# Last sequence of a fused two-layer tower: the four output blocks of its expert layer in four banks, the pairs of experts taken one after another

### What is the reference?

```python
rh = jax.nn.relu(features @ router_w1 + router_b1)
expert_logits = jax.nn.softmax(rh @ router_w2 + router_b2, axis=-1)
top_w, top_i = jax.lax.top_k(expert_logits, TOP_K)          # TOP_K = 2, E = 6, D = H = 64
routing_weights = jax.nn.softmax(top_w, axis=-1)
h1 = jax.nn.relu(jnp.einsum('bsd,edh->bseh', features, expert_w1) + expert_b1)
h2 = jax.nn.relu(jnp.einsum('bseh,ehf->bsef', h1, expert_w2) + expert_b2)
expert_out = jnp.einsum('bsef,efo->bseo', h2, expert_w3) + expert_b3
sel = jnp.take_along_axis(expert_out, top_i[:, :, :, None], axis=2)
h = h + jnp.sum(sel * routing_weights[..., None], axis=2)
```

### Which lines change?

Layer 3 of the last sequence gets a step of its own (`ol@3.p`, one for each pair). Its four blocks write to four attention banks (`m_pair[0]`, `m_pair[1]`, `s_bank[0]`, `c_bank`). The four bias products come first, then all four blocks' products of pair 0, of pair 1, of pair 2, each pair after a wait for its own ScalarE move. `osum` adds up in `s_bank[1]`, no longer in `c_bank`. The step tables of all five engines are new, for all sequences; their last entries are shown.

```diff
-    a.activation(out_sb[b % 2][:, k], c_bank[:, 0:D], ACT.Copy).then_inc(last_copied.sem, 1)
+    a.activation(out_sb[b % 2][:, k], s_bank[1][:, 0:D], ACT.Copy).then_inc(last_copied.sem, 1)
...
-    v.tensor_tensor(o_tmp[k % 2][:], bank("o", b, k)[:, 0:E1 * D].rearrange("p (e d) -> p e d", e=E1),
+    v.tensor_tensor(o_tmp[k % 2][:], (last_bank if b == LAST else partial(bank, "o"))(b, k)[:, 0:E1 * D].rearrange("p (e d) -> p e d", e=E1),
...
+            def last_bank(b, k):
+                return (m_pair[:, 0, :], m_pair[:, 1, :], s_bank[0], c_bank)[k]
...
-                                               in0=bank("o", b, n)[:, e * D:(e + 1) * D], scalar=r_gate[:, n, e:e + 1],
+                                               in0=last_bank(b, n)[:, e * D:(e + 1) * D], scalar=r_gate[:, n, e:e + 1],
...
+            def third_layer_last(b, p):
+
+                if p == 0:
+                    pe.wait_ge(max_ready.sem, max_ready.at(b, BLOCKS - 1))
+                    pe.wait_ge(probs_ready.sem, probs_ready.at(b, BLOCKS - 1))
+                    pe.wait_ge(contexts_in.sem, contexts_in.at(b, PAIRS - 1))
+                    for n in range(NB):
+                        t_.matmul(last_bank(b, n)[:, 0:E1 * D], ones_rows[:], bias_rows[:, R_3:R_G], start=True, stop=False,
+                                  skip_group_check=True)
+                pe.wait_ge(layer2_in.sem, layer2_in.at(b, p))
+                for n in range(NB):
+                    last = product(last_bank(b, n)[:, columns(p)], [(e2_t[:, p, columns(n)],
+                                                                     e3_crossed[:] if p == CROSSED else e3_w[:, p, :])], start=False)
+                    if p == EP - 1:
+                        last.then_inc(experts1_ready.sem, 1)
...
-                t_.matmul(c_bank[:, 0:D], id32[:], h3[b % 2][:, k], start=True, stop=False, skip_group_check=True)
+                t_.matmul(s_bank[1][:, 0:D], id32[:], h3[b % 2][:, k], start=True, stop=False, skip_group_check=True)
...
 PE_STEPS, the end of the table:
-e2@2.0 e2@2.2 warm@2.14 o@2.0 xt4@3 o@2.1 rh@3 o@2.2 e1@3.0 e1@3.1 rl@3 e1@3.2 o@2.3 e2@3.0 e2@3.2 warm@2.9 o@3.0 o@3.1
-o@3.2 o@3.3 osum@3.1
+e2@2.0 e2@2.2 warm@2.12
+o@2.0 xt4@3 o@2.1 rh@3 o@2.2 e1@3.0 e1@3.1 o@2.3 rl@3 e1@3.2 e2@3.0 e2@3.2 ol@3.0 ol@3.1 ol@3.2 osum@3.1
...
 ACT_STEPS, the end:
-e2@2.0 e2@2.1 e2@2.2 xt4@3 rh@3 e1@3.0 e1@3.1 e1@3.2 router_exp@3 e2@3.0 e2@3.1 e2@3.2 second_exp@3 out@3.1 store_last@3
+e2@2.2 xt4@3 rh@3 e1@3.0 e1@3.1 e1@3.2 router_exp@3 e2@3.0 second_exp@3 e2@3.1 e2@3.2 out@3.1 store_last@3
...
 DVE_STEPS, the end:
-centre4@3 route_end@2 parts4@3 o@2.0 o@2.1 o@2.2 rl@3 o@2.3 route@3 route_end@3 o@3.0 o@3.1 o_last@3
+o@2.0 o@2.1 o@2.2 o@2.3 rl@3 route@3 route_end@3 o@3.0 o@3.1 o_last@3
```

More of the change, by code:

```diff
@@ L19 @@
 import struct
+from functools import partial
 from contextlib import ExitStack
@@ L94 @@
 PE_STEPS = """
[L95 to L119, removed]
@@ L120 @@
-warm@2.18 e2@1.0 o@0.3 warm@2.6 gate@3 y@3.0 xt3@2 y@3.1 zl@2 y@3.2 y@3.3 vl@2 e1@1.2 lg@2.0 lg@2.1 lg@2.2 lg@2.3 e2@1.2 av@2
-warm@2.6 xt3@3 o@1.0 zl@3 vl@3 o@1.1 o@1.2 lg@3.0 xt4@2 lg@3.1 lg@3.2 rh@2 o@1.3 lg@3.3 rl@2 e1@2.0 e1@2.1 av@3 e1@2.2
-e2@2.0 e2@2.2 warm@2.14 o@2.0 xt4@3 o@2.1 rh@3 o@2.2 e1@3.0 e1@3.1 rl@3 e1@3.2 o@2.3 e2@3.0 e2@3.2 warm@2.9 o@3.0 o@3.1
-o@3.2 o@3.3 osum@3.1
+warm@0.27 xq@0 warm@0.2 spread_bn@0 conv@0 warm@0.4 turn_heads@0 warm@0.58 xq@1 turn_head_peaks@0 warm@0.9
+spread_heads@0 warm@0.22 xt1@0 conv@1 warm@0.15 z@0.0 z@0.1 warm@0.2 z@0.2 warm@0.2 max@0.0 max@0.1 warm@1.9 z@0.3
@@ new lines @@
+turn_wo@0 warm@1.5 max@0.2 warm@1.14 max@0.3 warm@1.14 max@0.4 warm@1.16 shift@0.0 warm@1.2 xq@2 warm@1.3 max@0.5
+fold_model@0 warm@1.15 max@0.6 scores@0.0 max@0.7 scores@0.1 ctx@0.0 scores@0.2 ctx@0.1 shift@0.1 max@0.8 scores@0.3
+ctx@0.2 xt1@1 max@0.9 scores@0.4 ctx@0.3 max@0.10 z@1.0 turn_weight_peaks@0 scores@0.5 max@0.11 ctx@0.4
+spread_weights@0 scores@0.6 shift@0.2 z@1.1 ctx@0.5 max@0.12 scores@0.7 z@1.2 z@1.3 max@0.13 scores@0.8 ctx@0.6
+max@0.14 scores@0.9 ctx@0.7 max@0.15 scores@0.10 ctx@0.8 max@1.0 shift@0.3 scores@0.11 max@1.1 ctx@0.9 scores@0.12
@@ new lines @@
+max@1.2 ctx@0.10 scores@0.13 max@1.3 ctx@0.11 scores@0.14 max@1.4 shift@1.0 ctx@0.12 ctx@0.13 max@1.5 scores@0.15
+ctx@0.14 max@1.6 scores@1.0 ctx@0.15 max@1.7 scores@1.1 ctx@1.0 max@1.8 scores@1.2 shift@1.1 vo@0.0 sums@0.0 max@1.9
+scores@1.3 vo@0.1 vo@0.2 scores@1.4 max@1.10 vo@0.3 scores@1.5 max@1.11 ctx@1.1 ctx@1.2 ctx@1.3 max@1.12 scores@1.6
+shift@1.2 conv@2 ctx@1.4 scores@1.7 ctx@1.5 ctx@1.6 scores@1.8 ctx@1.7 xt2@0 scores@1.9 max@1.13 hid@0 ctx@1.8
+max@1.14 xt1@2 ctx@1.9 scores@1.10 xq@3 z@2.0 max@1.15 z@2.1 gate@0 y@0.0 y@0.1 y@0.2 ctx@1.10 shift@1.3 max@2.0
@@ new lines @@
+scores@1.11 y@0.3 max@2.1 scores@1.12 ctx@1.11 max@2.2 scores@1.13 z@2.2 z@2.3 max@2.3 scores@1.14 ctx@1.12 shift@2.0
+scores@1.15 max@2.4 ctx@1.13 ctx@1.14 ctx@1.15 scores@2.0 max@2.5 vo@1.0 scores@2.1 max@2.6 vo@1.1 sums@1.0 scores@2.2
+max@2.7 ctx@2.0 ctx@2.1 max@2.8 shift@2.1 xt3@0 vo@1.2 scores@2.3 max@2.9 vo@1.3 scores@2.4 max@2.10 ctx@2.2
+scores@2.5 max@2.11 ctx@2.3 scores@2.6 max@2.12 conv@3 zl@0 vl@0 shift@2.2 scores@2.7 ctx@2.4 ctx@2.5 scores@2.8
+ctx@2.6 ctx@2.7 max@2.13 scores@2.9 lg@0.0 xt1@3 lg@0.1 max@2.14 scores@2.10 lg@0.2 lg@0.3 z@3.0 ctx@2.8 xt2@1 z@3.1
@@ new lines @@
+scores@2.11 max@2.15 hid@1 av@0 z@3.2 shift@2.3 ctx@2.9 ctx@2.10 max@3.0 gate@1 y@1.0 max@3.1 scores@2.12 ctx@2.11
+max@3.2 scores@2.13 y@1.1 z@3.3 scores@2.14 max@3.3 y@1.2 shift@3.0 max@3.4 scores@2.15 ctx@2.12 ctx@2.13 max@3.5
+ctx@2.14 ctx@2.15 max@3.6 scores@3.0 y@1.3 max@3.7 scores@3.1 ctx@3.0 max@3.8 scores@3.2 ctx@3.1 max@3.9 scores@3.3
+sums@2.0 shift@3.1 vo@2.0 vo@2.1 xt4@0 max@3.10 scores@3.4 vo@2.2 max@3.11 scores@3.5 ctx@3.2 ctx@3.3 max@3.12
+scores@3.6 shift@3.2 rh@0 ctx@3.4 scores@3.7 max@3.13 vo@2.3 xt3@1 scores@3.8 rl@0 zl@1 vl@1 scores@3.9 max@3.14
@@ new lines @@
+ctx@3.5 ctx@3.6 ctx@3.7 max@3.15 scores@3.10 ctx@3.8 ctx@3.9 scores@3.11 shift@3.3 xt2@2 lg@1.0 lg@1.1 ctx@3.10
+ctx@3.11 scores@3.12 lg@1.2 lg@1.3 hid@2 e1@0.0 ctx@3.12 scores@3.13 av@1 gate@2 y@2.0 scores@3.14 y@2.1 scores@3.15
+ctx@3.13 ctx@3.14 ctx@3.15 y@2.2 e1@0.1 vo@3.0 sums@3.0 y@2.3 vo@3.1 e1@0.2 vo@3.2 xt4@1 vo@3.3 e2@0.0 e2@0.2 rh@1
+warm@2.5 o@0.0 e1@1.0 e1@1.1 o@0.1 rl@1 xt2@3 o@0.2 hid@3 warm@2.19 e2@1.0 o@0.3 warm@2.8 gate@3 y@3.0 xt3@2 y@3.1
+zl@2 y@3.2 y@3.3 e1@1.2 lg@2.0 lg@2.1 e2@1.2 vl@2 lg@2.2 lg@2.3 o@1.0 av@2 xt3@3 warm@2.7 zl@3 vl@3 o@1.1 warm@2.7
@@ L124 @@
+o@1.2 lg@3.0 warm@2.7 xt4@2 lg@3.1 lg@3.2 rh@2 o@1.3 lg@3.3 rl@2 e1@2.0 e1@2.1 av@3 e1@2.2 e2@2.0 e2@2.2 warm@2.12
+o@2.0 xt4@3 o@2.1 rh@3 o@2.2 e1@3.0 e1@3.1 o@2.3 rl@3 e1@3.2 e2@3.0 e2@3.2 ol@3.0 ol@3.1 ol@3.2 osum@3.1
 """
@@ L129 @@
 weight_scales@0 max@0.12 max@0.13 max@0.14 max@0.15 max@1.0 max@1.1 max@1.2 max@1.3 max@1.4 max@1.5 max@1.6 max@1.7
-max@1.8 sums@0.0 vo@0.0 max@1.9 vo@0.1 max@1.10 vo@0.2 max@1.11 vo@0.3 max@1.12 moments2@0 conv@2 moments1@2 centre2@0
+max@1.8 sums@0.0 vo@0.0 max@1.9 vo@0.1 max@1.10 vo@0.2 max@1.11 vo@0.3 max@1.12 conv@2 moments2@0 moments1@2 centre2@0
 parts2@0 centre1@2 parts1@2 max@1.13 max@1.14 hid@0 gate@0 max@1.15 causal_scales@0 gate_end@0 y@0.0 y@0.1 max@2.0
-y@0.2 max@2.1 y@0.3 max@2.2 max@2.3 moments3@0 max@2.4 centre3@0 parts3@0 max@2.5 max@2.6 sums@1.0 vo@1.0 max@2.7
@@ L133 @@
[L133 to L141, removed]
-centre4@3 route_end@2 parts4@3 o@2.0 o@2.1 o@2.2 rl@3 o@2.3 route@3 route_end@3 o@3.0 o@3.1 o_last@3
+y@0.2 max@2.1 y@0.3 max@2.2 max@2.3 moments3@0 centre3@0 max@2.4 parts3@0 max@2.5 max@2.6 sums@1.0 vo@1.0 max@2.7
@@ new lines @@
+vo@1.1 max@2.8 vo@1.2 max@2.9 vo@1.3 max@2.10 max@2.11 moments2@1 conv@3 max@2.12 moments1@3 centre1@3 centre2@1 zl@0
+parts1@3 max@2.13 lg@0.0 lg@0.1 parts2@1 lg@0.2 lg@0.3 max@2.14 max@2.15 hid@1 av@0 max@3.0 moments4@0 gate@1 max@3.1
+gate_end@1 y@1.0 max@3.2 y@1.1 max@3.3 y@1.2 max@3.4 centre4@0 max@3.5 max@3.6 parts4@0 max@3.7 y@1.3 max@3.8 sums@2.0
+max@3.9 vo@2.0 vo@2.1 max@3.10 moments3@1 max@3.11 centre3@1 vo@2.2 max@3.12 parts3@1 max@3.13 vo@2.3 rl@0 moments2@2
+max@3.14 centre2@2 parts2@2 max@3.15 zl@1 route@0 lg@1.0 lg@1.1 lg@1.2 lg@1.3 hid@2 av@1 gate@2 gate_end@2 y@2.0
@@ new lines @@
+moments4@1 centre4@1 y@2.1 route_end@0 parts4@1 y@2.2 sums@3.0 vo@3.0 y@2.3 vo@3.1 vo@3.2 vo@3.3 moments3@2 moments2@3
+o@0.0 centre2@3 parts2@3 o@0.1 rl@1 o@0.2 centre3@2 route@1 hid@3 parts3@2 gate@3 o@0.3 gate_end@3 y@3.0 y@3.1 y@3.2
+zl@2 y@3.3 lg@2.0 lg@2.1 moments3@3 lg@2.2 lg@2.3 centre3@3 route_end@1 parts3@3 o@1.0 av@2 moments4@2 zl@3 centre4@2
+parts4@2 o@1.1 o@1.2 lg@3.0 lg@3.1 lg@3.2 o@1.3 lg@3.3 rl@2 route@2 av@3 moments4@3 route_end@2 centre4@3 parts4@3
+o@2.0 o@2.1 o@2.2 o@2.3 rl@3 route@3 route_end@3 o@3.0 o@3.1 o_last@3
@@ L143 @@
 """
 ACT_STEPS = """
[L145 to L148, removed]
+xq@0 bn_rows@0 xq@1 xt1@0 z@0.0 z@0.1 z@0.2 z_whole@0.0 z_whole@0.1 stack@0.0 z@0.3 z_whole@0.2 z_whole@0.3 shift@0.0
@@ L149 @@
```

(41 more changed lines are left out.)

### What did one profiled run look like?

The page is one execution under the profiler, slowest core; times in us unless marked ns, Lnnn a source line. Parts: engine busy times, 40 slices in busy tenths (PEclk is TensorE's granted clock), DMA queues, the critical chain, the costliest instruction groups (busy, mean ns, idle before and its releaser), DMA issues.

```text
span 269.1 us, 5454 instructions; the slowest of 8 cores (267.2 to 269.1 us)
## 1 busy us (share of the span) xinstructions
PE 253.9 (94%) x1872; PEld 124.3 (46%) x1878; DVE 215.7 (80%) x555; ACT 153.3 (57%) x216; POOL 134.9 (50%) x258
## 2 busy tenths in 40 slices
PE   6999899999999999999999999999999979889995
PEld 6866132223523422542363235433546654557665
DVE  5899877666879788879978888884878888997754
ACT  3062578777459749467896365758732582234450
POOL 4439304899860385473303757320178615555552
PEclk9999799999999999999999999999999999999998
DMA  5924500322200130220031022000000000001010
GB/s 115 281 74 117 117 3 2 72 51 60 60 3 0 45 78 1 62 59 2 2 76 41 14 50 60 3 0 4 0 1 5 0 0 2 19 1 22 0 22 19
DMA packets 12040, 10.37 MB, mean 39 GB/s; under 512 B 4398, under 2 KB 11246, under 8 KB 11886
## 3 DMA queue, kind: packets, MB, share of 16 engines
q1 hardware_dynamic: 11410, 9.71, 14.9%
q10 hardware_dynamic: 604, 0.33, 0.6%
HBM read 3.12 MB, written 0.52 MB: 14 GB/s over the span
## 4 chain that ended last, share of the span: by engine, by line
PE 61%; DVE 20%; issue 6%; ACT 5%; POOL 5%; DMA 2%; SPq 1%; DVEq 0%; ACTq 0%
PE g_bank L1435 24%; PE c_bank L1628 18%; PE s_bank L1612 10%; PE m_bank L1435 5%; DVE shift L1219 3%; DMA x_in<-x 2%; DVE shift_wide L1219 2%; DVE part_sum L1247 2%; DVE ln_stats L1149 1%; ACT hid L939 1%; POOL ln_r L767 1%; POOL vo_tmp L791 1%; ACT probs L918 1%; ACT e_t L993 1%; ACT L939 1%
## 5 line engine op out<-in xcount | busy, mean ns | idle before, releaser
L918 ACT ACTIVATE probs<-s_bank,exp_scale 128x1024 f32<-128x1024 f32 x64 | 71.2, 1112 | 36.6 <-PE s_bank L1612 34.3
L1219 DVE TENSOR_REDUCE shift<-m_bank 128x2 f16<-128x1020 f32 x60 | 73.1, 1219 | 20.0 <-PE m_bank L1435 19.3
L1628 PE MATMUL c_bank<-probs,xn 128*64 128x512 f32 (+1 forms) x256 | 65.8, 617 | 0.0
L785 POOL TENSOR_TENSOR z_all<-z_whole,z_all 128x512 f16<-128x512 f32 x16 | 18.7, 1183 | 37.4 <-ACT z_whole L883 37.4
L791 POOL TENSOR_TENSOR y_tmp<-y_tmp 128x256 f32<-128x256 f32 x14 | 10.5, 748 | 40.0 <-DVE y_tmp L1294 39.9
L767 POOL TENSOR_TENSOR ln_r<-ln_var,minus_half 128x4 f32<-128x4 f32 x16 | 17.0, 1063 | 22.0 <-DVE ln_var L1154 21.9
L1628 PEld LDWEIGHTS c_bank<-probs,xn 128*64 128x64 f32 (+1 forms) x256 | 14.6, 136 | 28.3 <-issue 26.3
L1612 PE MATMUL s_bank<-q_both,k_twice 64*128 64x512 f16 x128 | 25.1, 388 | 0.5 <-ACT probs L918 0.3
L1612 PE MATMUL s_bank<-q_shift,k_one 64*128 64x512 f16 x128 | 24.8, 383 | 0.0
L1435 PE MATMUL m_bank<-k_twice,q_both 64*128 64x510 f16 x112 | 21.6, 381 | 0.4 <-DVE shift L1219 0.3
L845 ACT ACTIVATE xt<-g_bank 128x512 f16<-128x512 f16 (+1 forms) x16 | 11.2, 703 | 13.0 <-PE g_bank L1531 10.3
(11 more groups left out here) (259 smaller groups left out, 513.3 us busy)
## 6 DMA issues: line engine op xcount, KB each, us to landing
q_both<-z_all SPq DMA_DIRECT2D x16, 128.0 KB, 2.4
k_twice<-z_all SPq DMA_DIRECT2D x15, 128.0 KB, 2.4
wide<-wide_pack SPq DMA_DIRECT2D x1, 1164.0 KB
x_in<-x SPq DMA_DIRECT2D x4, 256.0 KB, 6.8
q_shift<-z_all SPq DMA_DIRECT2D x16, 64.0 KB, 2.1
k_one<-z_all SPq DMA_DIRECT2D x15, 64.0 KB, 2.0
w_raw<-lin_pack SPq DMA_DIRECT2D x1, 400.0 KB
out<-out_sb SPq DMA_DIRECT2D x3, 96.0 KB
```

What stands on the lines that cost most here:

```text
L785: g.tensor_tensor(z_all[:, k, 1, :], z_whole[k % 2][:], z_all[:, k, 0, :], ALU.subtract).then_inc(heads_lo_in.sem, 1)
L918: a.activation(probs[m % PROBS][:], s_pair[:], ACT.Exp, scale=exp_scale[:, of:of + 1]).then_inc(probs_ready.sem, 1)
L1219: v.tensor_reduce(to, max_banks(b, m)[:, :, 0:T], axis=AX, op=ALU.max, negate=True).then_inc(max_ready.sem, 1)
L1628: last = t_.matmul(c_bank[s * D:(s + 1) * D, :], xn1[b % 2][0:keys, j, :], probs[q % PROBS][0:keys, s, :], start=j == 0, stop=j == NB - 1, ...
```

### What were the times without the change?

| what | value |
|---|---|
| time, median of 3 runs | 270.71 us (270.65 to 270.94) |
| the profiled execution: its own time | 270.79 us |
| the profiled execution: span of the slowest core (core 6) | 269.1 us (all cores 267.2 to 269.1) |
| busy: PE | 253.9 us (94%) |
| busy: DVE | 215.7 us (80%) |
| busy: ACT | 153.3 us (57%) |
| busy: POOL | 134.9 us (50%) |
| chain that ended last, by engine | PE 61%, DVE 20%, issue 6%, ACT 5%, POOL 5% |
| 261.1 to 269.1 us: PE busy, DVE busy | 4.99 us, 4.22 us |
| 215 to 235 us: PE busy, DVE busy | 17.34 us, 17.87 us |

### What happened to the run time?

The edit hardly moved the run time (+0.25%).

The changed kernel takes 271.27 us (median of 12 runs, 270.99 to 271.76) against 270.65 us in the same session: a ratio of 1.0025, with a 95% interval of 1.0016 to 1.0034. It is 0.6 us slower, where 1.5 us faster was forecast. The predicted range ended at 270.5.

What follows compares the result with a forecast made beforehand. The last sequence's end was taken as bound by a serial chain: ScalarE's moves, TensorE's layer 3, VectorE's small operations, stores. Gaining 1.5 us there, with the tables' reordering at zero, gave 269.2 us, range 267.9 to 270.5.

Steps and rivals of the forecast that it cites:

- 1.5 us gained at the end of the last sequence: Last sequence's layer 3: products start earlier, so VectorE's twelve operations end at 265.4 instead of 266.9 us.
- the term at zero: Other stages under the new step tables: same work, only reordered; cost counted as zero, spread about 1 us.
- The biases fit before the first pair is moved (259.9): Last sequence's layer 3: bias products done before ScalarE's first move ends, so pair 0 ends at about 260.8 us.
- the forecast 3.3 us to VectorE's end: VectorE after its first scaling can begin (262.05): two scalings of 0.56 us, then 2.2 us for twelve operations, ending 265.4.
- One pair of four blocks takes about 0.9 us, and VectorE becomes the bound: Layer 3: pairs end at about 260.8, 261.7 and 262.6 us; VectorE's scalings, no longer hidden behind TensorE's blocks, bound.
- TensorE's sum for block 1 and GpSimd's for block 0 end before VectorE does: End of last sequence: both sums finish before VectorE's end at 265.4 us, and the other bank adds nothing.
- The named rival: New order puts TensorE behind VectorE row maxima: two cost 2.4 us, giving about 271.6 us; chance of slower 0.10.

### Why was the prediction wrong?

The forecast was 269.2 us: 1.5 us gained at the end of the last sequence, and nothing for the new step tables.

**The main cause.** The new tables cost about 1.2 us, more than the new layer-3 step gains. The new step alone in the old tables takes 269.91 us against 270.46 (ratio 0.9982). With all new tables but for one early stretch of TensorE's it takes 270.5 against 270.46 (1.0002), and with that stretch too, which is the change, 271.27 against 270.65 (1.0025). The mean spans over all timed runs say the same: 267.2, 267.9 and 268.4 us, and 267.9 before. So about half of the tables' cost lies in that stretch and about half in the rest.

The early stretch puts more ahead of the first thing on TensorE that the attention waits for. Before the transpose of the attention weights' peaks there now stand 58 spare products and the transpose of the next sequence's signs, where 36 spares stood. VectorE's reduction of the peaks starts at 12.76 instead of 10.98 us in the mean of the cores, up to 13.74, and the first exponential follows 16.25 us behind it, where it was 16.34. With the new stretch alone in the old kernel it takes 273.3 against 270.7; there about 1.3 us of the loss are a fall of TensorE's clock that the profiled run of the changed kernel does not show, so that this run confirms the direction and not the size.

Of the rest, the traces place two pieces. With the early stretch in its old order, a subtraction on VectorE (`ln_d`) ahead of the first exponential takes 1.15 to 1.35 us in the new tables and 0.4 us in the old ones, and what follows comes 0.36 us later; what makes it longer stays open. From the first exponential to the last layer 2 it is 229.62 us in the new tables and 229.42 in the old ones, 0.20 us.

The wait at the transpose is seen side by side in two cores of the changed kernel. Core 4, timeline:

```profile
7.52 3.40 PE L1465 MATMUL s_bank<-idb 128*128 128x128 bf16 x58
10.76 0.39 PE L1520 MATMUL g_bank<-idb,x_sign 128*128 128x128 bf16 x4
10.98 0.27 PE L1479 MATMUL c_bank<-id,amax 128*4 128x128 f32 x1
```

Core 1 (its VectorE had the peaks ready at 10.55 us), the timeline of TensorE and the reduction on VectorE that the peaks come from:

```profile
8.85 4.45 PE L1465 MATMUL s_bank<-idb 128*128 128x128 bf16 x58
...
13.14 0.39 PE L1520 MATMUL g_bank<-idb,x_sign 128*128 128x128 bf16 x4
13.36 0.27 PE L1479 MATMUL c_bank<-id,amax 128*4 128x128 f32 x1
```

```profile
9.87 0.68 DVE L1079 TENSOR_REDUCE amax<-s_bank 128x4 f32<-128x512 f32 x1
```

The peaks lay ready for 2.8 us on core 1, and for 1.4 us on core 4, while TensorE did other work. In the kernel before, four of the eight cores had their transpose 0.15 us after VectorE's peaks, as on core 1:

```profile
10.31 0.27 PE L1474 MATMUL c_bank<-id,amax 128*4 128x128 f32 x1 [0.35 <-DVE amax L1077]
```

The slowest of the eight cores sets the time, and each of the twelve runs of the changed kernel had at least two of the late ones (268.9 us or more).

**"The new tables leave the work of the other stages as it is, and reorder it ... I count it as zero with a spread of about 1 us."** This is the step that turned the sign: the term at zero measured 1.2 us. The work was in fact not the same, as the number of spare products is part of a table, and the start of TensorE's table has 36 before and 58 after ahead of the peaks. The spares' price stood in the trace before: 36 of them took 2.8 to 3.0 us on four cores. One look at which step waits behind them would have given about 1.2 us for 22 more (0.056 us each at the faster of their two rates) and more at the slower one.

**"The biases fit before the first pair is moved (259.9)."** That is, layer 3's bias products are done when ScalarE has moved the first pair of layer 2. Wrong, and the mis-sized term of the gain. ScalarE's move of pair 0 ends there, but TensorE is in layer 2 until 259.97 (twelve instructions, 1.93 us from 258.04), and the biases take 0.6 us behind it. In the changed kernel pair 0 starts 2.53 us after layer 2, where the forecast had 1.86. So VectorE's first scaling comes 4.73 us after layer 2 and not 4.0, and from there the forecast 3.3 us to VectorE's end are right (3.33). The forecast gain of 1.5 us fell short by 0.5 and not 0.7, as it counted from 266.89 for VectorE's end before: that is the end of the eleventh of the twelve small operations, and the last ends at 267.09. ScalarE's moves ended before TensorE wanted them (the third 262.76, its products from 263.95).

**One pair of four blocks takes about 0.9 us, and VectorE becomes the bound.** Both right: the pairs start at 262.17, 263.06 and 263.95, and VectorE follows the last pair of block 0 at once with its two scalings and twelve additions. VectorE's end moved by 0.98 us against the start of layer 2, on every core, also with the new step alone in the old kernel.

**TensorE's sum for block 1 and GpSimd's for block 0 end before VectorE does.** They do, but too late for the stores. The timeline before and after, ScalarE's copy of that sum, the two stores of SyncE (L649, then L651) and the last store on ScalarE's queue:

```profile
266.13 0.22 ACT L1000 ACTIVATE out_sb<-c_bank 128x64 f32<-128x64 f32 x1 [5.00 <-PE c_bank L1771]
...
266.43 0.89 SPq L649 DMA_DIRECT2D out<-out_sb  x2
...
267.11 0.60 ACTq L1005 DMA_DIRECT2D out<-out_sb  x1
```

```profile
267.04 0.23 ACT L1002 ACTIVATE out_sb<-s_bank 128x64 f32<-128x64 f32 x1 [4.28 <-PE s_bank L1795]
...
267.34 0.89 SPq L651 DMA_DIRECT2D out<-out_sb  x2
...
267.73 0.59 ACTq L1007 DMA_DIRECT2D out<-out_sb  x1
```

Before, the first of SyncE's stores was issued 0.7 us ahead of VectorE's end; after, 0.4 us, and the second queues behind it: VectorE had its block ready at 267.50, and it starts at 267.76, where before it was ready at 266.89 and started at 266.92. Behind VectorE's last operation the span goes on for 2.27 us instead of 2.02, in the mean of the cores (2.27 or 2.28 in each of the five kernels with the new step, 2.02 and 2.01 in the two without). Of the 1.5 us, 0.7 to 0.75 are left, and the new step alone measured 0.55 us in the time.

**The named rival**, a TensorE held behind one more row maximum, is not what happened: it would have cost 2.4 us, and from the first exponential to the last sequence's layer 2, where all but the first few row maxima lie, a core with a steady clock takes 0.20 us more.

So the forecast had the gain in the right place and twice too large, and put at nothing a loss that is larger than the gain.

### What carries over to other kernels?

A table of steps is part of a change, its filler too: for each step that moved past another, ask who waits for it, most of all before the first long stage, where a delay shifts all that follows. When a wait is taken away, look for the time at which the engine itself is free, and not only for the time at which the data are there. At the end of a kernel, check each of the parallel paths to the last store, as the shortened one may no longer be last.
